# Quantising two activation tensors by column halves, with GpSimd's bias split started later and its share of the hidden tensor given to VectorE and ScalarE

**Trace summary.** One profiled execution on the slowest core, in us unless ns is written; L12 is line 12 of the kernel. 1 busy time (PEld: TensorE's weight loads), 2 busy tenths in 40 slices (PEclk: granted clock), 3 DMA queues, 4 the chain that ended last, 5 costly groups with the idle time before them and its releaser, 6 DMA issues.

```text
span 248.7 us, 3882 instructions
## 1 busy us (share of the span) xinstructions
PE 199.0 (80%) x1348; PEld 117.6 (47%) x1348; DVE 179.5 (72%) x327; ACT 149.8 (60%) x232; POOL 152.6 (61%) x268
## 2 busy tenths in 40 slices
PE   5989997969999978496699877993979893678750
PEld 2646664435454544122276633441346771566440
DVE  1588886986768767888954698739389768559763
ACT  3678779996768606285800226758968785793200
POOL 6239658380000499901609035998997998878885
PEclk9999999999999999889569999998899998599996
DMA  6899400000000000000000000000000000000011
GB/s 208 317 377 390 150 1 1 3 3 0 3 0 3 3 0 0 0 0 0 4 0 0 0 3 0 1 0 3 0 3 0 0 3 11 10 24 20 25 42 42
DMA packets 6676, 10.25 MB, mean 41 GB/s; under 512 B 640, under 2 KB 5504, under 8 KB 6528
## 3 DMA queue, kind: packets, MB, share of 16 engines
q1 hardware_dynamic: 6656, 9.99, 11.5%
HBM read 8.94 MB, written 1.05 MB: 40 GB/s over the span
## 4 chain that ended last, share of the span: by engine, by line
POOL 30%; PE 28%; DVE 21%; issue 9%; ACT 7%; DMA 3%; SPq 1%; POOLq 0%; ACTq 0%; DVEq 0%
POOL ne L559 9%; PE banks L1334 5%; PE banks L1471 4%; POOL rs L434 3%; PE banks L1366 3%; PE banks L1286 3%; DVE gmax L1037 3%; DMA xs<-in_x 3%; PE banks L1318 3%; POOL nt L561 3%; POOL xb L529 2%; POOL xb L534 2%; POOL late L580 2%; DVE s L892 2%; POOL late L585 2%
## 5 line engine op out<-in xcount | busy, mean ns | idle before, releaser
L783 ACT ACTIVATE early<-vaug,nt 128x1024 bf16<-128x1024 f32 x40 | 45.8, 1144 | 16.0 <-POOL nt L561 9.0
L1255 PE MATMUL banks<-ident_h 128*128 128x512 f16 x150 | 37.6, 392 | 2.7 <-DVE ident_h L822 2.7
L681 ACT ACTIVATE probs<-banks,nbound 128x1024 f32<-128x1024 f32 x32 | 34.2, 1121 | 8.7 <-PE banks L1318 8.3
L1604 PE MATMUL banks<-wfin,probs 128*128 128x256 f32 x96 | 23.7, 403 | 4.6 <-ACT probs L791 4.6
L559 POOL TENSOR_SCALAR ne<-signs,na,nb 128x1 f32<-128x1 f32 x32 | 23.4, 731 | 1.6 <-ACT early L783 1.5
L1255 PEld LDWEIGHTS banks<-ident_h 128*128 128x128 f16 x150 | 14.5, 102 | 18.1 <-DVE ident_h L822 2.7
L1604 PEld LDWEIGHTS banks<-wfin,probs 128*128 128x128 f32 x96 | 19.0, 203 | 7.8 <-issue 3.8
L1334 PE MATMUL banks<-probs,vaug 128*32 128x256 f32 x256 | 17.1, 385 | 0.2 <-ACT probs L681 0.2
L1286 PE MATMUL banks<-wqkv,xnT 128*128 128x512 f32 x32 | 15.5, 606 | 0.9 <-ACT xnT L647 0.9
L1144 DVE SCALAR_TENSOR_TENSOR w1s<-vaug,tpos 128x1024 f32<-128x1024 f32 x8 | 10.2, 1279 | 7.2 <-POOL tpos L566 7.2
L1187 DVE SCALAR_TENSOR_TENSOR probs<-vaug,thresh 128x1024 f32<-128x1024 f32 x8 | 11.6, 1484 | 4.2 <-DVE flag L1164 2.6
(11 more groups left out here) (217 smaller groups left out, 494.1 us busy)
## 6 DMA issues: line engine op xcount, KB each, us to landing
row<-in_rows SPq DMA_DIRECT2D x1, 1536.0 KB, 10.6
xs<-in_x SPq DMA_DIRECT2D x4, 256.0 KB, 6.3
w1s<-in_w SPq DMA_DIRECT2D x1, 1024.0 KB, 12.9
w2s<-in_w SPq DMA_DIRECT2D x1, 1024.0 KB, 9.7
wsyn<-in_wsyn_t SPq DMA_DIRECT2D x1, 1024.0 KB, 11.3
wfin<-in_wout_t SPq DMA_DIRECT2D x1, 1024.0 KB, 13.7
out_x<-late SPq DMA_DIRECT2D x8, 128.0 KB, 1.7
wqkv<-in_w_qkv SPq DMA_DIRECT2D x1, 768.0 KB, 5.5
```

What stands on the lines that cost most here:

```text
L681: nc.scalar.activation(probs[:, u % 4, :], pairs[u % 2][:, :], ACT.Exp, bias=nbound[:, 0:1], scale=DH ** -0.5 / QK_SCALE ** 2).then_inc(ex ...
L783: nc.scalar.activation(junk[len(counts) % 2], zp[:, t % 4, :], ACT.Sign, bias=nt[:, t, i:i + 1], accum_out=signs[:, t, i:i + 1]).then_inc( ...
L1255: nc.tensor.matmul(bank(bk), ident_h[:, :], ident_h[:, :].unsqueeze(1).broadcast_to([P, 4, P]), start=True, stop=True)
L1604: ins = nc.tensor.matmul(bank(6 + t % 2)[:, 0:D], hT[:, t % 2, P * f:P * f + P], tfin[:, f, :], start=(f == 0), stop=(f == FT - 1))
```

**Starting point.**

| what | value |
|---|---|
| time, median of 3 runs | 252.14 us (250.01 to 252.72) |
| the profiled execution: its time, its span | 250.58 us, 248.7 us |
| PE busy | 199.0 us (80%) |
| DVE busy | 179.5 us (72%) |
| ACT busy | 149.8 us (60%) |
| POOL busy | 152.6 us (61%) |
| granted clock of TensorE over the span | 0.943 |
| granted clock, 97.0 to 103.0, 103.0 to 107.0, 107.0 to 114.0 us | 1.00, 0.67, 0.94 |
| granted clock, 114.0 to 117.4, 117.4 to 123.1, 123.1 to 132.0 us | 1.00, 0.55, 0.71 |

**Computes.**

```python
def _quant_per_tensor(x):
    scale = jnp.maximum(jnp.max(jnp.abs(x)) / QMAX, EPS)
    q = jnp.clip(jnp.round(x / scale), -QMAX, QMAX).astype(jnp.int8)
    return (q, scale)
def _dyn_quant_linear(x, w, b):
    qx, sx = _quant_per_tensor(x)
    qw, sw = _quant_per_channel(w)
    acc = jnp.matmul(qx.astype(jnp.int32), qw.T.astype(jnp.int32))
    return acc.astype(jnp.float32) * (sx * sw) + b
# first layer: y is its attention block's output, 1024 tokens x 256
h = _dyn_quant_linear(y, w1, b1)            # 1024 tokens x 1024
h = jax.nn.gelu(h, approximate=False)
x = x + _dyn_quant_linear(h, w2, b2)
# second layer, conditioning
scores = jnp.einsum('bnh,h->bn', keys / rms * rms_weight, query)
# second layer, feed-forward
z = x_flat @ ternary_quant(W_syn).T + b_syn
# ... top 102 of 1024 kept, second product, layer norm, residual
```

**Change tried.** The maximum over partitions is now taken by one product of the broadcast column with the identity and one DVE reduction. For y, that column is ready ahead of the last copy of y. y is quantised in two column halves, and the first product starts on the first half; `sc1` is computed between the halves. The last Gelu tile is written and reduced in halves. POOL computes `lnbo` and `wq` first, then waits until y is quantised before it splits the bias; it quantises no tile of h any more (tile 4 now gets its first pass from ACT, 2 and 6 are DVE's). DVE computes `key_dir` while it would wait for PE ahead of the second scale, and PE has more warming products there.

```diff
-        POOL_F = (2, 6)
-        ACT_F = (1, 3, 5, 7)
+        ACT_F = (1, 3, 4, 5, 7)
# GpSimd
+            step(pool.tensor_tensor(lnbo, r("ln_beta"), r("b_out"), ALU.add))
+            pool.tensor_tensor(wq, r("rms_w"), r("query"), ALU.mult).then_inc(lnbo_ready, 1)
+            pool.wait_ge(yq_ready, 5)
+            for j in range(2):
                 step(pool.tensor_scalar(bsyn3[32 * j:32 * j + 32, :], bs[32 * j:32 * j + 32, :], 1.0, 1.0, ALU.mult,
                                         ALU.mult))
+                step(pool.tensor_scalar(bsb, bs, 1.0, 1.0, ALU.mult, ALU.mult))
+                step(pool.tensor_tensor(bs, bs, bsb, ALU.subtract))
+            pool.tensor_scalar(bsyn3[64:96, :], bs[64:96, :], 1.0, 1.0, ALU.mult, ALU.mult).then_inc(bsyn_ready, 1)
             pool.wait_ge(bsyn_ready, 1)
-            pool.wait_ge(sx_ready, 2)
-            for f in POOL_F:
-                step(pool.tensor_scalar(hid[:, f, :], hid[:, f, :], sx_inv[:, 1:2], ROUND, ALU.mult, ALU.add))
-                pool.tensor_scalar(hq[:, f, :], hid[:, f, :], 1.0, -ROUND, ALU.mult, ALU.add).then_inc(hq_pool, 1)
# ScalarE
-            nc.scalar.activation(tmp[:, :], yT[:, 1, :], ACT.Identity, bias=round_col[:, 0:1],
-                                 scale=sx_inv[:, 0:1]).then_inc(y_scaled, 1)
+            for n in range(2):
+                nc.scalar.activation(tmp[:, 512 * n:512 * n + 512], yT[:, 1, 512 * n:512 * n + 512], ACT.Identity,
+                                     bias=round_col[:, 0:1], scale=sx_inv[:, 0:1]).then_inc(y_scaled, 1)
             for f in range(FT):
                 act.wait_ge(f1_ready, f + 1)
-                nc.scalar.activation(hid[:, f, :], pairs[f % 2][:, :], ACT.Gelu,
+                if f == 0:
+                    act.wait_ge(yq_ready, 3)
+                for cols_ in ([slice(0, T * P)] if f < FT - 1 else [slice(0, 512), slice(512, T * P)]):
+                    nc.scalar.activation(hid[:, f, cols_], pairs[f % 2][:, cols_], ACT.Gelu,
# VectorE
+                ins = dve.tensor_reduce(ymax[:, b:b + 1], bank(7), AX.X, ALU.max, apply_absolute_value=True)
+                if b == B - 1:
+                    step(ins)
+                    column_max(ymax[:, :], 0)
...
+            def column_max(src, n):
+                dve.tensor_reduce(amax[:, n:n + 1], src, AX.X, ALU.max).then_inc(am_col, 1)
+            def scale_from(n):
+                dve.wait_ge(am_all, n + 1)
+                step(dve.tensor_reduce(sx[:, n:n + 1], bank(4 - 4 * n)[:, 0:P], AX.X, ALU.max))
+                step(dve.tensor_scalar(sx[:, n:n + 1], sx[:, n:n + 1], 1.0 / QMAX, 1e-8, ALU.mult, ALU.max))
+                return dve.reciprocal(sx_inv[:, n:n + 1], sx[:, n:n + 1])
...
+            for n in range(2):
+                half = slice(512 * n, 512 * n + 512)
+                step(dve.tensor_scalar(yT[:, 0, half], yT[:, 0, half], sx_inv[:, 0:1], ROUND, ALU.mult, ALU.add))
+                dve.tensor_scalar(yq[:, 0, half], yT[:, 0, half], -ROUND, None, ALU.add).then_inc(yq_ready, 1)
+                dve.wait_ge(y_scaled, n + 1)
+                dve.tensor_scalar(yq[:, 1, half], tmp[:, half], -ROUND, None, ALU.add).then_inc(yq_ready, 1)
+                if n == 0:
+                    dve.tensor_scalar(sc1[:, :], s1[:, :], sx[:, 0:1], None, ALU.mult).then_inc(yq_ready, 1)
...
+            for n in range(2):
+                dve.wait_ge(gelu_done, FT + n)
+                ins = dve.tensor_reduce(gmax[:, FT - 1 + n:FT + n], hid[:, FT - 1, 512 * n:512 * n + 512], AX.X, ALU.max,
+                                        apply_absolute_value=True)
             step(ins)
+            column_max(gmax[:, :], 1)
+            for k in range(KD):
+                step(dve.scalar_tensor_tensor(out=key_dir_junk, in0=wk[:, k, :], scalar=1.0, in1=wq, op0=ALU.mult,
+                                              op1=ALU.mult, accum_out=key_dir[:, k:k + 1]))
+            scale_from(1).then_inc(sx_ready, 1)
# TensorE
-                nc.tensor.transpose(bk[0:1, 0:P], amax[:, n:n + 1], ident[:, :]).then_inc(am_row, 1)
-                pe.wait_ge(am_one, n + 1)
-                nc.tensor.matmul(bk[:, P:P + 1], ones[0:1, :], amax1[0:1, n:n + 1], start=True,
+                nc.tensor.matmul(bank(4 - 4 * n)[:, 0:P], amax[:, n:n + 1].broadcast_to([P, P]), ident[:, :], start=True,
                                  stop=True).then_inc(am_all, 1)
-            pe.wait_ge(yq_ready, 3)
+                    if f == 0:
+                        pe.wait_ge(yq_ready, 3 * n + 2)
-            pe.wait_ge(gelu_done, FT)
+            keep_warm(6, 6)
             spread_max(1)
-            keep_warm(6, 2)
+            keep_warm(7, 6)
```

More of the change, by code:

```diff
@@ L192, in build @@
         amax = sb("amax", [P, 2])
-        amax1 = sb("amax1", [1, 2])
         sx = sb("sx", [P, 2])
@@ L203, in build @@
         scale2 = ggt
-        gmax = sb("gmax", [P, FT])
+        gmax = sb("gmax", [P, FT + 1])
         wsum = sb("wsum", [P, 2 * KD])
@@ L324, in build @@
         am_col = sem("am_col")
-        am_row = sem("am_row")
-        am_one = sem("am_one")
         am_all = sem("am_all")
@@ L332, in build @@
         gelu_done = sem("gelu_done")
-        hq_pool = sem("hq_pool")
         h_scaled = sem("h_scaled")
@@ L495, in _ @@
             step(pool.tensor_scalar(bs, r("b_syn"), ssyn_inv[:, 0:1], 1.0, ALU.mult, ALU.mult))
-            for j in range(3):
+            step(pool.tensor_tensor(lnbo, r("ln_beta"), r("b_out"), ALU.add))
+            pool.tensor_tensor(wq, r("rms_w"), r("query"), ALU.mult).then_inc(lnbo_ready, 1)
+            pool.wait_ge(yq_ready, 5)
+            for j in range(2):
                 step(pool.tensor_scalar(bsyn3[32 * j:32 * j + 32, :], bs[32 * j:32 * j + 32, :], 1.0, 1.0, ALU.mult,
                                         ALU.mult))
[L499 to L503, removed]
+                step(pool.tensor_scalar(bsb, bs, 1.0, 1.0, ALU.mult, ALU.mult))
+                step(pool.tensor_tensor(bs, bs, bsb, ALU.subtract))
+            pool.tensor_scalar(bsyn3[64:96, :], bs[64:96, :], 1.0, 1.0, ALU.mult, ALU.mult).then_inc(bsyn_ready, 1)
             pool.wait_ge(bsyn_ready, 1)
-            pool.tensor_tensor(wq, r("rms_w"), r("query"), ALU.mult).then_inc(lnbo_ready, 1)
-            pool.wait_ge(sx_ready, 2)
-            for f in POOL_F:
-                step(pool.tensor_scalar(hid[:, f, :], hid[:, f, :], sx_inv[:, 1:2], ROUND, ALU.mult, ALU.add))
-                pool.tensor_scalar(hq[:, f, :], hid[:, f, :], 1.0, -ROUND, ALU.mult, ALU.add).then_inc(hq_pool, 1)
             def residual(t):
@@ L737, in _ @@
                 act.wait_ge(f1_ready, f + 1)
-                nc.scalar.activation(hid[:, f, :], pairs[f % 2][:, :], ACT.Gelu,
-                                     bias=col[:, COLS["b1"][0] + f:COLS["b1"][0] + f + 1],
-                                     scale=sc1[:, f:f + 1]).then_inc(gelu_done, 1)
+                if f == 0:
+                    act.wait_ge(yq_ready, 3)
+                for cols_ in ([slice(0, T * P)] if f < FT - 1 else [slice(0, 512), slice(512, T * P)]):
+                    nc.scalar.activation(hid[:, f, cols_], pairs[f % 2][:, cols_], ACT.Gelu,
+                                         bias=col[:, COLS["b1"][0] + f:COLS["b1"][0] + f + 1],
+                                         scale=sc1[:, f:f + 1]).then_inc(gelu_done, 1)
             act.wait_ge(sx_ready, 2)
-            act.wait_ge(gelu_done, FT)
+            act.wait_ge(gelu_done, FT + 1)
             for f in ACT_F:
@@ L961, in move_y @@
                 dve.wait_ge(y_ready, b + 1)
-                dve.tensor_reduce(ymax[:, b:b + 1], bank(7), AX.X, ALU.max, apply_absolute_value=True)
+                ins = dve.tensor_reduce(ymax[:, b:b + 1], bank(7), AX.X, ALU.max, apply_absolute_value=True)
+                if b == B - 1:
+                    step(ins)
+                    column_max(ymax[:, :], 0)
                 dve.tensor_copy(yT[:, :, S * b:S * b + S],
                                 bank(7).rearrange("p (m n) -> p m n", m=KD)).then_inc(y_moved, 1)
+            def column_max(src, n):
[5 more added lines that the diff above has]
+                return dve.reciprocal(sx_inv[:, n:n + 1], sx[:, n:n + 1])
             def move_wT(i):
@@ L1013, in _ @@
                     ternary_scales()
[L1015 to L1022, removed]
@@ L1024, in _ @@
             dve.wait_ge(y_moved, B)
-            scale_from(ymax[:, :], 0).then_inc(sx_ready, 1)
+            scale_from(0).then_inc(sx_ready, 1)
             dve.wait_ge(sx_ready, 1)
[L1027 to L1030, removed]
@@ L1031, in _ @@
-            dve.tensor_scalar(sc1[:, :], s1[:, :], sx[:, 0:1], None, ALU.mult).then_inc(yq_ready, 1)
+            for n in range(2):
[6 more added lines that the diff above has]
+                    dve.tensor_scalar(sc1[:, :], s1[:, :], sx[:, 0:1], None, ALU.mult).then_inc(yq_ready, 1)
@@ L1032, in _ @@
             dve.wait_ge(s2row_ready, 1)
```

(29 more changed lines are left out.)

**Effect.** Change in run time: -2.7%.

| | before | after |
|---|---|---|
| time, median | 252.43 us (250.01 to 253.3, 4 runs) | 244.63 us (244.3 to 244.95, 4 runs) |
| ratio, 95% interval | 1 | 0.9732 [0.9679, 0.9784] |
| profiled execution: time, span | 250.58, 248.7 us | 244.33, 242.5 us |
| PE, DVE, ACT, POOL busy | 199.0, 179.5, 149.8, 152.6 us | 198.8, 175.1, 151.5, 146.1 us |
| granted clock of TensorE | 0.943 | 0.956 |

The kernel is faster by 2.7%. The ratio is taken from fast runs alone and answers to 6.7 us; the medians, of all runs, differ by 7.8 us, and the two profiled executions by 6.3. To see where, four marks are read in the timeline of each kernel: the start of the last output projection of the attention block, the start of the reciprocal that makes each `sx_inv`, and the start of the first Gelu pass; the end is that of the second product.

A forecast was written before the change was run, and what follows sets the result against it. The prediction took DVE to set the pace from the scale of y to the second product's last tile; savings of 3.9 + 0.3 + 0.3 + 3.1 = 7.6 us gave a forecast of 244.5 us, range 241.5 to 248.5.

The forecast's parts named there:

- DVE, slowed by GpSimd, paces the stage: From the scale of y (97.1 us) to the second feed-forward product's last tile (131.9 us), DVE sets the pace and PE waits.
- Scale of y to the first Gelu pass: Quantising y: with GpSimd silent and halves, Gelu starts some 3.2 us after `sx_inv` instead of 7.1, saving 3.9 us.
- The one-step maximum and its overlap: Ahead of quantising y: the shorter maximum and its overlap with the copy save 0.3 us.
- A net saving of 0.3 us for the maxima of h: Maxima of h: halving the last tile gives about 0.4 us, `key_dir` in the wait takes it back; net 0.3.
- single-source reductions hardly slow beside GpSimd: Maxima of h: DVE's reductions, 1.17 us a tile, hardly slow beside the bias split; the opposite case slows them by half (3 us).
- Scale of h to the end of the second product: Quantising h: DVE's tiles 7.6 us, then 24 products 3.8 us; 11.4 instead of 14.5, saving 3.1, clock up to 1 more.
- the sum, 7.6 us: Whole changed stage: savings of 3.9, 0.3, 0.3 and 3.1 us, all on the path, sum to 7.6 us.

**Why the prediction was right, and where its terms were off.**

The main cause of the outcome: GpSimd's elementwise passes no longer run at the same time as DVE's in the two quantisations. The kernel before with only GpSimd's parts of the change (its bias split started once y is quantised, no tile of h for it) took 243.45 us, ratio 0.9595, the whole gain; everything else without them took 254.09 us, ratio 1.0069. In the quantisation of y, four passes of DVE took 5.93 us in the kernel before and 2.36 us with GpSimd's parts alone; that is the whole difference of the way from the scale to the first Gelu pass.

- That DVE, slowed by GpSimd, paces the stage: right for the most part; only in the last 8.8 us of the second product was PE, in the kernel before, busy without a gap, as it was behind with its products. DVE's pass of 2.60 us on the second tile of y took 0.69 us with GpSimd's parts of the change alone. Letting the bias split start early in the kernel after took the time to 250.6 us; giving two tiles of h back to GpSimd took it to 246.88.
- Scale of y to the first Gelu pass, saving 3.9 us by silence of GpSimd and by halves: 3.45 measured, 7.27 to 3.82. Counted from the end of the reciprocal, the first half was ready after 1.6 us and not 1.3, of which 0.17 is a wait for ScalarE's part, behind a table load of 1.28 us; the second half took 1.3 and not 1.4; PE's last products took 0.75 and not 0.4. The halves, named as part of the saving, bring nothing: without them, and GpSimd away, the way is 3.69 us. PE starts 0.7 us sooner on a half (1.89 us after the scale's start, against 2.57), and DVE pays for it with twice the passes (0.43 us for 512 columns, 0.69 for 1024): its last ends after 3.07 us against 2.29.
- The one-step maximum and its overlap, 0.3: 0.37 measured. For h it gives nothing, since `key_dir` fills the wait: from the column's maximum to the scale 1.52 us in the kernel after, 1.55 with the old two-step one.
- A net saving of 0.3 us for the maxima of h, from halving the last tile (0.4), which `key_dir` was to take back: the step that failed. These two terms do not add up to 0.3, and 0.82 was measured, and not from the halving. In the kernel before TensorE ran at half clock from about 104.4 to 107.8 us, and Gelu waited 0.68 us for the products of the third tile. With PE no longer left without work for 4.1 us ahead of it, the clock stays at 1.00 and that wait is gone. With a whole last tile and GpSimd's parts alone the stretch is 12.17 us against 12.20 with halves: two half reductions take 1.27 us where one took 1.17, and DVE, busy without a gap, is what ends last.
- That single-source reductions hardly slow beside GpSimd: right, 1.15 us in place of 1.17.
- Scale of h to the end of the second product, saving 3.1 us, up to 1 more by the clock: 3.68 measured. DVE's eight tiles took 8.04 us and not 7.6; the last 24 products took 2.8 us and not 3.8, because 0.157 us each came from products that ran at a mean granted clock of 0.71, more than half of the time at 0.50, and was taken for PE's pace. Of the 3.68 us, 1.0 is gained before DVE's last pass and 2.7 behind it, where PE no longer has a backlog at a low clock; the forecast gave the clock at most 1.
- So that the sum, 7.6 us, comes so near the 7.8 by the medians is in part luck. Terms miss in opposite ways, the stage gained 8.3 us by the profiles, the ratio answers to 6.7 us, and the head varies by 2 us from execution to execution.
- The clock is a link between DVE's delay and the time, and keeping it up by itself brought nothing. With more warming products alone the kernel before took 252.89 us, no gain, although in its profiled execution the clock held at 1.00 while h was quantised and that stretch was 2.5 us shorter; with the old warming the kernel after took 244.79, no loss. The clock fell where DVE's held passes left PE without work: in the kernel with more warming, with 0.05 us of work in 4.1, and, in the kernel with two tiles given back to GpSimd, after 1.3 in 5.4. It fell without held passes too: with GpSimd's parts alone it was at 0.50 from 116 to 119 us, after 1.53 us of work in 3.5. That cost nothing that shows, as PE had caught up before DVE's last tile; the stretch took 10.73 us there and 10.97 in the kernel after.

The rule behind this is told in the Trainium skill, "SBUF — State Buffer", section "Who interferes with whom": VectorE and GpSimd share one pair of SBUF ports under an exclusive lock, which whoever issues first keeps for the whole instruction; on trn2 `tensor_scalar` can take it and `tensor_reduce` never does. The trace agrees on each: a `tensor_scalar` on 128x8 elements took 2.08 us beside a subtraction of GpSimd and ended 0.03 us after it, and reductions beside GpSimd took 1.15 us against 1.17 with GpSimd idle. The same section has `tensor_tensor` with two SBUF inputs contend with GpSimd's reads; here DVE's scalar-tensor-tensor pass with two such inputs took 1.95 us beside the bias split and 1.27 with GpSimd idle.

On the clock, the page "TensorE: Matmul & The Clock Gate", section "What's actually happening", of the Trainium skill says that it is gated to 1.2 GHz by how busy PE has been. The windows here agree in the main: the granted clock was 0.50 after 0.05 us of work in 4.1. But with the extra warming products alone it stayed at 1.00 through a stretch with 0.72 us of work in 3, so a short lull did not always bring it down.

**What to carry to other kernels.**

Before giving a quarter of an elementwise stage to GpSimd, or leaving it a long side job there, look at what DVE's passes do at those times: when they end with GpSimd's, the help can cost more than it brings, as it did here, and moving the side job beside DVE's reductions got the time back without any other edit. Do that before cutting tiles into halves: here the halves gave nothing once GpSimd was away, and in the kernel with the early bias split five of the seven half-size and small passes were held. When PE's pace is to be taken from a row, read the granted clock of that stretch first.

**What the runs showed of the hardware that was not expected.**

- An instruction of DVE on 8 elements a partition was held for 1.86 us by one of GpSimd (2.08 us in place of 0.22), while one on a single element beside another GpSimd pass took its usual 0.15.
- It goes both ways: a GpSimd copy of 1024 columns that took 1.04 us at best took 1.90 in the kernel after when it began under DVE's two-input pass; it ended at 104.89, 0.91 us after DVE's at 103.98.
- The loss from an early bias split (5.97 us) and that from GpSimd's two tiles (2.25 us) add up to 8.2; both together cost 9.5 by the medians, each of its own occasion. In the stage by the profiles the losses are 6.0, 2.7 and 9.3 us.
